# A rebuilt prologue, direct transfers for the first shifts, and expert weights fetched ahead of their tokens

**Profiler page.** The page is one execution under the profiler, slowest core; times in us unless marked ns, Lnnn a source line. Parts: engine busy times, 40 slices in busy tenths (PEclk is TensorE's granted clock), DMA queues, the critical chain, the costliest instruction groups (busy, mean ns, idle before and its releaser), DMA issues.

```text
span 348.5 us, 6205 instructions
## 1 busy us (share of the span) xinstructions
PE 304.0 (87%) x2430; PEld 104.1 (30%) x2430; DVE 186.7 (54%) x406; ACT 288.6 (83%) x328; POOL 123.2 (35%) x122
## 2 busy tenths in 40 slices
PE   0885859888899899996999899999999999999983
PEld 0452712211212332231133332323133141423262
DVE  5939974776867879640316453261236443433054
ACT  1197757889999999995998889898999989899920
POOL 8420200750000000038748667384827015242500
PEclk9999557999999999998999999999999999999999
DMA  6036269488101211014334524143434204050319
GB/s 181 0 115 187 66 210 372 137 209 104 56 23 48 87 46 56 3 39 116 106 105 70 153 40 92 23 71 95 67 89 81 73 30 66 6 91 0 32 40 264
DMA packets 35745, 31.78 MB, mean 91 GB/s; under 512 B 3704, under 2 KB 30544, under 8 KB 35712
## 3 DMA queue, kind: packets, MB, share of 16 engines
q1 hardware_dynamic: 27248, 24.00, 21.7%
q0 software_dynamic: 8464, 7.35, 14.0%
HBM read 14.36 MB, written 16.97 MB: 90 GB/s over the span
## 4 chain that ended last, share of the span: by engine, by line
PE 53%; DVE 17%; ACT 14%; issue 8%; DMA 5%; POOL 1%; SPq 1%; ACTq 0%; DVEq 0%
PE bank L1234 25%; PE bank L1216 13%; ACT probs L743 11%; PE bank L1290 5%; DVE probs L1057 4%; PE bank L1283 3%; PE bank L1178 2%; DVE passed L942 1%; POOL parts L627 1%; DVE y_acc L1078 1%; DMA xn<-total_dram 1%; PE bank L1276 1%; DVE above L954 1%; PE bank L1142 1%; DVE xn L776 1%
## 5 line engine op out<-in xcount | busy, mean ns | idle before, releaser
L743 ACT ACTIVATE probs<-bank 128x1024 f32<-128x1024 f32 x272 | 255.5, 1062 | 22.7 <-PE bank L1216 21.9
L1234 PE MATMUL bank<-probs,v_grp 128*32 128x512 f32 (+3 forms) x1280 | 149.8, 550 | 9.8 <-DVE probs L1057 9.0
L1216 PE MATMUL bank<-q_aug,k_aug 51*128 51x512 bf16 (+3 forms) x640 | 89.0, 357 | 3.1 <-ACT probs L743 2.0
L652 POOL DMA_INDIRECT total_dram<-m_space,token x32 | 52.0, 1626 | 69.4 <-DVE m_space L1043 62.1
L1057 DVE TENSOR_TENSOR probs<-probs,causal 128x512 f32<-128x512 f32 (+1 forms) x80 | 45.1, 586 | 41.8 <-ACT probs L743 41.8
L627 POOL DMA_INDIRECT parts<-xn_dram,token x32 | 32.8, 1026 | 86.3 <-DVE gate L1024 76.8
L1216 PEld LDWEIGHTS bank<-q_aug,k_aug 51*128 51x128 bf16 x640 | 22.2, 94 | 117.2 <-ACT probs L743 91.5
L1234 PEld LDWEIGHTS bank<-probs,v_grp 128*32 128x32 f32 x1280 | 27.2, 109 | 61.2 <-issue 31.8
L1033 DVE COPY m_space<-bank 128x512 f32<-128x512 f32 x16 | 11.0, 689 | 27.2 <-PE bank L1283 27.2
L1043 DVE TENSOR_TENSOR m_space<-bank,gate 128x512 f32<-128x512 f32 x8 | 5.5, 689 | 30.4 <-PE bank L1290 30.4
L1078 DVE COPY y_acc<-bank 128x512 f32<-128x512 f32 x16 | 11.0, 690 | 18.6 <-PE bank L1234 18.6
(11 more groups left out here) (133 smaller groups left out, 212.9 us busy)
## 6 DMA issues: line engine op xcount, KB each, us to landing
y_dram<-y_acc SPq DMA_DIRECT2D x16, 256.0 KB, 2.4
q_aug<-product_dram SPq DMA_DIRECT2D x32, 96.0 KB
k_aug<-product_dram SPq DMA_DIRECT2D x32, 96.0 KB, 2.2
w_x<-in_L_ffn_w_dram POOLq DMA_DIRECT2D x16, 128.0 KB, 2.8
product_dram<-parts SPq DMA_DIRECT2D x4, 384.0 KB, 3.0
product_dram<-parts SPq DMA_DIRECT2D x6, 256.0 KB, 3.2
product_dram<-parts SPq DMA_DIRECT2D x2, 768.0 KB, 4.8
x_sb<-in_L_attn_x_dram SPq DMA_DIRECT2D x4, 256.0 KB, 3.9
```

Of the source, the lines that this page charges most:

```text
L652: pool.indirect_dma_start(total_dram, bass.IndirectOffsetOnAxis(ap=token[:, e, t:t + 1], axis=0), y_exp[:, e % 2, t, :], None, compute_op= ...
L743: act.activation(dst, src, ACT.Exp, scale=SCALE).then_inc(s_exp, 1)
L1216: last = pe.matmul(scores[(NU * g + u) % SB][:, a, at:at + width], k_aug[HEAD_ROWS[a], p, j * P:(j + 1) * P], q_aug[HEAD_ROWS[a], p, c * N ...
L1234: last = pe.matmul(acc[32 * h:32 * h + 32, first:first + width], v_grp[:, g % 2, j, h, :], probs[:, (NS * g + k) % PB, h, at:at + width], ...
```

**Timings so far.**

| | us |
|---|---|
| median of three runs | 351.4 |
| the profiled execution | 350.45 |
| its span, first to last instruction | 348.5 |
| TensorE busy | 304.0 (87%) |
| ScalarE busy | 288.6 (83%) |
| VectorE busy | 186.7 (54%) |
| POOL busy | 123.2 (35%) |
| first exponential (line 743) starts | 44.45 |

**Task.**

```python
xn = _layernorm(x, axis=-1)
x = x + _L0_attn_ref(xn, ...) + _L0_ffn_ref(xn, ...)
...
qkv = jnp.einsum('btc,dc->btd', x, W_attn) + b_attn
att = jnp.einsum('bhqd,bhkd->bhqk', q, k) * scale
att = jnp.where(causal, att, -jnp.inf)
y = jnp.einsum('bhqk,bhkd->bhqd', jax.nn.softmax(att, axis=-1), v)
...
probs = jax.nn.softmax(jnp.einsum('bsd,ed->bse', x, choice_w), axis=-1)
G, I = jax.lax.top_k(jnp.swapaxes(probs, -1, -2), k)
h = jax.nn.silu(jnp.einsum('bekd,edf->bekf', x_in, w1))
out = jnp.zeros_like(x).at[b_idx, I].add(G[..., None] * jnp.einsum('bekf,efd->bekd', h, w2))
```

**Modification.** It has four parts.

1. *Order and work of the prologue.* TensorE runs 14 and later 4 extra products of the identity into a bank that nobody reads (`WARM`, `WARM_2`). POOL's memset of all of `k_aug` goes; the ones are sent by two transfers, the zeros in `q_aug` by two others. Input chunks 2 and 3 are loaded behind the weights. ScalarE writes the first bf16 part directly from PSUM (no fp32 `kT`/`qT` first) and squares that part; VectorE takes the remainder from PSUM. Queries and keys come ahead of values, which move behind the norms, and the logits are spread between them. There are three pieces of parts: chunk 0, chunk 1, chunks 2 and 3.
2. *Shifts.* Norms of all tiles land in one bank as 128 partitions (8 tiles of 16 heads) by 128 queries. VectorE takes the maximum of each row, TensorE transposes these columns into one row, VectorE takes running maxima over tiles (four steps on 256 numbers) and the flag, TensorE turns the row back into a column, and ScalarE takes the root with it as a scale per partition: two roots and one scaling for all 2048 queries.
3. *Transfers of the shifts.* Chunk 0's shifts go straight from `shift` in SBUF to `q_aug` by four transfers (`first_shifts`), two on SP's queue and two on ScalarE's. Chunk 1's are loaded by POOL's queue. `xn_dram` is written behind the staging of chunk 3.
4. *Experts.* The weights of expert 0 are fetched ahead of the wait for `s_token`, and those of experts 1 to 3 ahead of their tokens.

The core of the diff:

```diff
-    PIECES = [(0, N), (N, T)]
+    PIECES = [(0, N), (N, 2 * N), (2 * N, T)]
...
+        def first_shifts(queue, p):
+
+            for a in reversed(range(2)):
+                h = 2 * p + a
+                queue.dma_start(q_aug[HALF * a + ROWS:HALF * a + ROWS + 1, p, chunk(0)],
+                                shift[h:h + H * (TPC - 1) + 1:H, 0, :]).then_inc(s_stage_q[0], 16)
...
+            store_both(0, 0)
+            store_both(1, 0)
+            store_both(0, 1)
+            store_both(0, 2)
+            store_both(1, 1)
+            store_both(1, 2)
+            sp.wait_ge(s_dram[0], 16 * N_PIECE_DMAS)
             stage_products(sp, 0, chunk(0), s_stage_q[0])
             stage_k(sp, 0, chunk(0), s_stage_k[0])
...
+            sp.wait_ge(s_shift, 1)
+            first_shifts(sp, 1)
...
+            sp.wait_ge(s_dram[1], 16 * N_PIECE_DMAS)
+            stage_products(sp, 0, chunk(1), s_stage_q[1])
+            stage_k(sp, 0, chunk(1), s_stage_k[1])
+            for part in range(3):
+                store_both(2, part)
...
-            pool.memset(k_aug[:, :, :], 1.0).then_inc(s_const, 1)
...
+            pool.wait_ge(s_xn, NC)
             step(pool.memset(future[:, :], 0.0))
...
+            pool.wait_ge(s_shiftzero, 16)
+            pool.wait_ge(s_shiftsent[0], 16)
+            stage_shifts(pool, 0, chunk(1), s_shifts_1)
...
+            fetch_weights(0)
             pool.wait_ge(s_token, 1)
             for e in range(XB):
                 fetch(e)
+                if e + 1 < XB:
+                    fetch_weights(e + 1)
...
+            act.wait_ge(s_norm, 2 * NC)
+            act.wait_ge(s_keycol, 1)
+            for i in range(2):
+                act.activation(bound[:, i, :], flat(7)[:, (2 + i) * P:(3 + i) * P], ACT.Sqrt,
+                               scale=key_col[:, i:i + 1]).then_inc(s_mb, 1)
...
+            second_part(3, 1)
+
+            act.wait_ge(s_shift, 1)
+            first_shifts(act, 0)
...
+            def remainder(c, side):
+
+                dve.wait_ge(s_cast[side][c], 1)
+                dve.scalar_tensor_tensor(out=(kT, qT)[side][:, chunk(c)], in0=flat(3 * (c % 2) + 1 - side),
+                                         scalar=b_qk[:, 1 - side:2 - side], in1=parts[:, side, 0, chunk(c)],
+                                         op0=ALU.add, op1=ALU.subtract).then_inc(s_rem[side][c], 1)
...
+            dve.wait_ge(s_norm, 2 * NC)
+            dve.reduce_max(most[:, :, :], flat(7).rearrange("p (s i t) -> p s i t", s=2, i=2), AX.X)\
+               .then_inc(s_cols, 1)
...
-            remainder(1, 1, 1)
+            dve.wait_ge(s_const, N_CONST)
+            third_part(0, *PIECES[2])
+            third_part(1, *PIECES[2])
             with dve.If(loose > 0):
...
+            for i in range(WARM):
+                pe.matmul(flat(6)[:, 0:P], ident[:, :], ident[:, :], start=True, stop=True)
             pe.wait_ge(s_w, 48)
```

More of the change, by code:

```diff
@@ L166, in block_kernel @@
         kT = sb("kT", [P, T])
+        zeros = sb("zeros", [H, N], BF16)
         parts = sb("parts", [P, 2, 3, T], BF16)
@@ L298, in block_kernel @@
         s_sq = sem("squares_ready")
-        s_norm = [sem(f"{x}_norms_product") for x in ("key", "query")]
-        s_mm = sem("bound_squared_ready")
+        s_norm = sem("norms_product")
         s_mb = sem("bound_ready")
@@ new lines, in _ @@
+            for a in range(2):
+                sp.dma_start(q_aug[HALF * a + ROWS + 1:HALF * a + KR, :, chunk(0)],
+                             zeros[0:NSH - 1, :].unsqueeze(1).broadcast_to([NSH - 1, HG // 2, N]))\
+                  .then_inc(s_stage_q[0], 16)
+                sp.dma_start(k_aug[SHIFTS[a], :, :].rearrange("r p (m t) -> r (p m) t", t=P),
+                             ones_pp[0:NSH, :].unsqueeze(1).broadcast_to([NSH, HG // 2 * NT, P]))\
+                  .then_inc(s_ones, 16)
@@ L436, in store_shifts, with store_both @@
[L436 to L444 removed]
+                  .then_inc(s_dram[i], 16)
+            def store_both(i, part):
+                for side in range(2):
+                    store_part(i, side, part)
@@ L816, in shifts @@
-            def shifts(i, last):
-                a, b = PIECES[i]
-                dve.wait_ge(s_mb, last)
-                dve.tensor_scalar(shift[:, a:b], bound[:, a:b], -1.02, None, ALU.mult).then_inc(s_shift, 1)
-            def remainder(side, i, part):
-                a, b = PIECES[i]
-                src = (kT, qT)[side]
-                dve.wait_ge(s_cast[side][i], part + 1)
-                dst, done = ((src, s_rem), (parts[:, side, 2, :], s_cast))[part]
-                dve.tensor_tensor(dst[:, a:b], src[:, a:b], parts[:, side, part, a:b], ALU.subtract)\
-                   .then_inc(done[side][i], 1)
@@ new lines, in second_part, with third_part @@
+            def second_part(c, side):
+                dve.wait_ge(s_rem[side][c], 1)
+                dve.tensor_copy(parts[:, side, 1, chunk(c)], (kT, qT)[side][:, chunk(c)])\
+                   .then_inc(s_cast[side][c], 1)
+            def third_part(side, a, b):
+                for c in range(a // N, b // N):
+                    dve.wait_ge(s_cast[side][c], 2)
+                dve.tensor_tensor(parts[:, side, 2, a:b], (kT, qT)[side][:, a:b], parts[:, side, 1, a:b],
+                                  ALU.subtract).then_inc(s_cast[side][b // N - 1], 1)
@@ L1174, in _ @@
-            norms(NC - 1)
-            pe.wait_ge(s_mm, NC)
-            for n in range(NT):
-                last = pe.matmul(flat(6)[:, n * E:(n + 1) * E], xnT[:, n * P:(n + 1) * P], cwT[:, :],
-                                 start=True, stop=True)
-            last.then_inc(s_logit, 1)
-            pe.wait_ge(s_k, NC)
-            pe.wait_ge(s_q, NC)
+            queries_and_keys(0)
+            transpose_xn(1)
+            transpose_xn(2)
+            queries_and_keys(1)
+            transpose_xn(3)
@@ new lines, in _ @@
+            queries_and_keys(2)
+            queries_and_keys(3)
+            pe.wait_ge(s_const, 3)
+            norms(0)
+            norms(1)
+            norms(2)
+            norms(3)
+            logits(0)
+            pe.wait_ge(s_rem[0][2], 1)
+            pe.wait_ge(s_rem[1][2], 1)
+            pe.wait_ge(s_cols, 1)
+            for side in range(2):
+                for i in range(2):
+                    last = pe.transpose(flat(0)[0:1, (2 * side + i) * P:(2 * side + i + 1) * P],
+                                        most[:, side, i:i + 1], ident[:, :])
@@ new lines, in _ @@
+            last.then_inc(s_rows, 1)
+            value_products(0)
+            logits(1)
+            pe.wait_ge(s_rem[0][3], 1)
+            pe.wait_ge(s_keyrow, 1)
+            for i in range(2):
+                last = pe.matmul(flat(4)[:, i:i + 1],
+                                 key_row[:, 0, PRE + NB * i:PRE + NB * (i + 1), :].rearrange("o n h -> o (n h)"),
+                                 ident[0:1, 0:1], start=True, stop=True)
+            last.then_inc(s_keycol_ps, 1)
+            value_products(1)
```

427 lines of the change are left out of this document (216 added, 211 removed).

**Predicted.** It took a prologue chain passing between engines until 50.05 us and the first expert's gather as where time could be won, TensorE binding from 205 to 270. Gains 9.0 + 0.4 + 1.7 + 1.3 = 12.4 gave 339.0 us, range 333.5 to 346.

**After the run.** Change in run time: -3.0%.

The changed kernel takes **341.7 us** (median of five executions) where the kernel before took 351.4 beside it: ratio **0.9696**, 95% interval 0.9665 to 0.9728, faster. The forecast was 339.0, in 333.5 to 346.0. Four executions took 341.5 to 342.1 us and one 337.7; it is the 337.7 that was profiled, so its trace shows the change at its best, and what the other four lost has to be found by experiment.

A forecast was written before the change was run, and what follows sets the result against it.

The forecast's parts named there:

- T: Prologue's end: start of the first product of probabilities and values, 50.05 us before, forecast at 41.1, 9.0 earlier.
- The steps up to the shifts: Prologue: warm-up over at 8.1 us, ScalarE's parts from 14.1, squares done at 25.1, shifts scaled at 31.1.
- 35 to 36 for the first scores. That is hidden: Prologue: shift transfers allow first scores at 35 to 36 us, costing nothing because no mask can be used before 40.
- The first rival: Maxima stage, 22 to 26 us: TensorE's clock falls, small products, values and logits cost twice, T 48.8, total 346.7; 13%.
- The warm-up: Prologue start: extra identity products raise TensorE's clock, so chunk 0's wide products take 1.9 us, not 3.75.
- Casts beside POOL: Prologue: VectorE's casts may wait for POOL's constants, making T later by half a microsecond at most; nothing counted.
- 0.42 for chunk 1's shifts: Body's start, at 52.40 us: TensorE's 0.42 us wait for chunk 1's shifts goes; counted as 0.4.
- The second rival: Chunk 1 in the body: staging lands later than T + 1.93, some 3 us lost again, total 342; 8%.
- Gather: First expert's gather: wait ends with the last token gather at 159.6 instead of 161.29 us, 1.7 won, 0.7 at worst.
- Its clock, 1.3: First expert's gather: TensorE's clock no longer falls in the idle time, 1.3 us won, nothing as lower end.
- The clock behind T: Body's first products: low clock left as it was, no gain counted, up to 2 us allowed if it doesn't fall.
- The slower rival: Whole prologue: clock never rises ahead of the body, warm-up is pure delay, T 58.7, total about 357; 4%.

The follow-up runs named there:

- e1: The changed kernel run again with nothing edited, for a second trace; 344.3 us in one execution.
- e2: The changed kernel without TensorE's own branch and its part of the row-maximum path; 339.97 us, ratio 0.9641 to the kernel before.
- e3: The changed kernel without the 14 and the 4 warm-up matmuls; 338.6 us, ratio 0.9633 to the kernel before.
- e5: The changed kernel with the third piece's six stores held until TensorE and VectorE have passed their branches; 341.4 us, ratio 0.9699.
- e12: The kernel of e11, with GpSimd's settings of ones and spread matrix held until the threshold search ends; 334.68 us, ratio 0.9521.
- e11: The changed kernel with maxima-stage gaps filled, TensorE's branch early, router division behind the first mask, six matmuls in expert 0's gather wait; 337.18 us, ratio 0.9569.
- e7: The changed kernel with TensorE's wait for VectorE's value rows moved behind its branch; 338.83 us, ratio 0.9652.
- e9: The changed kernel with the never-taken row-maximum path cut to one head of four on TensorE and VectorE; 339.12 us, ratio 0.9637.
- e6: The changed kernel with three identity matmuls in each of TensorE's two idle stretches of the maxima stage; 338.54 us, ratio 0.9626.
- e8: The changed kernel, nothing edited, as the measure for other runs on its chip; 340.37 us, ratio 0.9662.

**Why the prediction was right, and where not.**

**T.** Forecast 41.1, measured 40.87 in the first trace, but by another path. The steps up to the shifts were foretold well and 1.0 to 1.8 us late: warm-up over at 7.06 (8.1), ScalarE's parts from 12.61 (14.1), squares done at 23.3 (25.1), the four maxima at 0.44 apiece (0.4), shifts scaled at 29.72 (31.1). The step that failed is "35 to 36 for the first scores. That is hidden": the forecast saw transfers there and took them for covered, but put no price on TensorE's own branch, which before had cost 0.47 and lain beside the logits. It costs 3.7 to 5.6 now, and the scores came at 37.68 at best, 41.97 in e1. In the first trace VectorE was through at 39.08, where the forecast has 40.2 (41.1 less 0.9 for the masks); the branch took 0.9 of these 1.1 us back, since T would have come at 40.0. That T agrees to 0.2 is luck.

**The first rival** (clock lost in the maxima stage, 13%) came true in part, and not rarely: in the profiles of e1, e2, e3 and e5 the clock fell between 28.4 and 29.6. Its place, the stage of the maxima, was right; its price was too high: T 45.16 in e1, not 48.8, since only the values and logits behind 28.4 paid, in 7.9 us instead of 4.6 (27.48 to 35.40, and 28.20 to 32.84 in the first trace). The code load, 1.9 us longer for it, was not in its sum. The median, 341.7, lies between the forecast and this rival. The 2.7 us between it and 339.0 go with a lower granted clock (0.959 to 0.960, where the 337.7 had 0.971); that they were lost at this place is argued from e1 and not shown, and e1 itself lost 2 us more at the search. Of the forecast's signs of being wrong, a clock of 0.50 before 34 did show, at 33.28 in the first trace and at 28.4 in e1.

**The warm-up.** That it lifts the clock was right (1.96, not 3.75); that it brings time was not: e3. The forecast's own numbers come near that: at 3.75 in place of 1.88 its wide products end at 15.0, 0.9 behind the 14.1 at which ScalarE is free; e3 lost 0.4 there, and 0.1 of it was left at the shifts.

**Casts beside POOL.** The bound of half a microsecond was looked for in the prologue, where the one cast beside POOL's constants took 0.46 us and the others 0.41, so next to nothing was lost; what POOL and VectorE took from each other came at 50 to 56, and it was part of e12's 1.7 to 2.5 us.

**0.42 for chunk 1's shifts**: gone, as foretold. The second rival (staging late) did not occur: no trace of the changed kernel or of a variant of it has a wait for chunk 1's rows.

**Gather.** The wait: 1.27 won (3.22 to 1.95), forecast 1.7. Its clock, 1.3: not won, the lower end, nothing, was the right one (0.89 from 140 to 152, where the forecast has "near 1.00"); e11 shows that the 1.3 was there to be had (1.6). The row that the 1.3 comes from ends at 165, and the clock was back only at 165.9, so it was a little too low.

**The sum.** The clock behind T, for which the forecast took no gain and allowed up to 2, gave 1.5 (11.1 less 9.2 and the 0.4). So the sum came out, 12.6 in span against 12.4, but by luck in part: the branch and the gather's clock, wrongly left out and wrongly counted, were made up by shifts that came early and by a gain that was taken as nothing.

**The slower rival** fell: no traced execution ran the whole prologue at the low clock.

Left open: what of the 9.2 at T came from the memset of k_aug that was removed, since putting it back alone was not tried; what the direct transfers of chunk 0's shifts gave, for the same reason; and why equal work ahead of 28.4 kept the clock in one execution and lost it in another.

**What to carry to other kernels.**

When a stage gets shorter, look at what it used to cover, and measure the control instructions in it again: a branch around code that is never run took 0.4 to 0.5 us on TensorE where the code behind it was at hand, 3.4 us where it had to be loaded, and up to 5.6 beside large stores. Reach it while the engine is still busy (e7 hid 2.2 us of it), or keep the code that is jumped over short. And follow a lead past the point where it is won: here a T 2.7 us earlier than the first trace's ended 1.4 us later than it (e9), and the gain came when a third engine's tables were moved away from the search that TensorE waits in (e12).

**What the runs showed that was not expected.**

A not taken path has a price that depends on the instructions ahead of it: 18 matmuls fewer in TensorE's program and the same jump took 0.37 us instead of 3.7 (e3, with 2.70 us paid eight scores later), as it does when the path is a quarter as long (e9).

With TensorE's clock kept or lost at 28.4 the same program had T at 40.87 or 45.16 and ended at 337.7 or 344.3. With two idle stretches of 0.8 us at 22 and 27 us filled by six products there was no late execution (e6), but neither was there one in e7 and e9, which leave them idle.

Small VectorE steps on 8 to 24 columns stretch from 0.18 us, or 0.32 for three, to 1.0 beside POOL's selects (e11 against e12), and three to 1.52 beside its memset (e8). The Trainium skill (SBUF — State Buffer, Who interferes with whom) has the two engines share a pair of ports, which for some forms of VectorE's instructions one engine takes for a whole instruction while the other waits; the rows of e11 agree with that, where VectorE's step ends at 54.04, about when the first of POOL's two selects must (halfway through their 2.24 us).
